# Patch embedding of a small vision model with the images as the stationary operand in plain float32

**Profiler page.** The page is one execution under the profiler, slowest core; times in us unless marked ns, Lnnn a source line. Parts: engine busy times, 40 slices in busy tenths (PEclk is TensorE's granted clock), DMA queues, the critical chain, the costliest instruction groups (busy, mean ns, idle before and its releaser), DMA issues. The chain is left out here.

```text
span 592.6 us, 7894 instructions
## 1 busy us (share of the span) xinstructions
PE 443.9 (75%) x2657; PEld 337.9 (57%) x2665; DVE 487.0 (82%) x698; ACT 378.5 (64%) x444; POOL 163.7 (28%) x197
## 2 busy tenths in 40 slices
PE   2467777778678777776765569999918879999994
PEld 2245455555455555554543359899916757666663
DVE  5479997999799979998877764346998998999996
ACT  2299979997899889994898873333114454334431
POOL 7000000000000000602133143333272466666665
PEclk9879998999799999998777869898966998999998
DMA  7969565546564656783000027878000000000001
GB/s 246 235 171 226 141 187 166 160 132 194 158 168 120 194 151 196 301 125 40 2 0 1 0 36 98 122 108 117 3 2 2 0 19 0 19 19 19 18 19 38
DMA packets 56571, 58.55 MB, mean 99 GB/s; under 512 B 6264, under 2 KB 53704, under 8 KB 56032
## 3 DMA queue, kind: packets, MB, share of 16 engines
q1 hardware_dynamic: 55600, 57.70, 41.0%
q10 hardware_dynamic: 944, 0.53, 0.3%
HBM read 55.79 MB, written 7.10 MB: 106 GB/s over the span
## 5 line engine op out<-in xcount | busy, mean ns | idle before, releaser
L1283 DVE TENSOR_TENSOR ring_lo<-arena,ring_hi 84x2048 fp32r<-84x2048 f32 x56 | 213.9, 3854 | 27.8 <-ACT ring_hi L1146 16.0
L1146 ACT ACTIVATE ring_hi<-arena 84x2048 fp32r<-84x2048 f32 x42 | 161.4, 3901 | 18.8 <-DMA arena<-in_x_dram 11.5
L1491 PE MATMUL ps<-ring_lo,w_hi 128*128 128x512 f32 x224 | 68.2, 427 | 53.1 <-DVE ring_lo L1283 53.0
L1485 PE MATMUL ps<-ring_hi,w_hi 128*128 128x512 f32 x224 | 91.1, 407 | 17.4 <-ACT ring_hi L1135 11.5
L1485 PE MATMUL ps<-ring_hi,w_lo 128*128 128x512 f32 x224 | 90.1, 402 | 0.0
L1491 PEld LDWEIGHTS ps<-ring_lo,w_hi 128*128 128x128 f32 x224 | 38.6, 192 | 82.4 <-DVE ring_lo L1283 77.1
L1584 PEld LDWEIGHTS ps<-arena 128*128 128x128 bf16 x1152 | 78.0, 173 | 2.4 <-issue 1.0
L1584 PE MATMUL ps<-arena 128*128 128x64 bf16 x1152 | 78.3, 231 | 0.0
L785 DVE COPY_PREDICATED arena<-arena,ps 128x512 f32<-128x512 int32 x99 | 72.1, 734 | 7.5 <-ACT arena L616 0.7
L1069 POOL MEMSET arena<- 64x1536 f32 x8 | 10.8, 1382 | 229.3 <-DVE ring_lo L1283 229.2
L951 PE MATMUL ps<-w_hi,ring_hi 128*128 128x512 f32 x132 | 59.6, 452 | 7.1 <-DVE arena L785 7.1
(11 more groups left out here) (177 smaller groups left out, 644.1 us busy)
## 6 DMA issues: line engine op xcount, KB each, us to landing
arena<-in_x_dram SPq DMA_DIRECT2D x192, 196.0 KB
arena<-toeplitz_copies SPq DMA_DIRECT2D x48, 192.0 KB, 7.3
toeplitz_copies<-toeplitz_rows SPq DMA_DIRECT2D x1, 4572.0 KB
out_dram<-h SPq DMA_DIRECT2D x14, 128.0 KB, 2.4
arena<-in_L_tok_W_dram SPq DMA_DIRECT2D x1, 1176.0 KB, 7.1
con<-in_constants_dram SPq DMA_DIRECT2D x1, 297.5 KB, 3.3
arena<-in_L_attn_W_proj_dram ACTq DMA_DIRECT2D x1, 256.0 KB, 6.8
arena<-in_L_attn_W_filt_dram ACTq DMA_DIRECT2D x1, 192.0 KB, 6.7
```

Of the source, the lines that this page charges most:

```text
L1146: act.activation(hi_chunk[0:ROWS, r], x_chunk[0:ROWS, u, :, k * CK:(k + 1) * CK], ACT.Copy).then_inc(high_parts_ready, 1)
L1283: dve.tensor_tensor(lo_chunk[0:ROWS, r], x_chunk[0:ROWS, u, :, k * CK:(k + 1) * CK], hi_chunk[0:ROWS, r].bitcast(F32), ALU.subtract).then_ ...
L1485: ins = pe.matmul(ps[:, u, :], w[:, a:a + HID], ring_hi[:, r, j * GT:(j + 1) * GT], start=(k == 0 and j == 0 and w is w_hi), stop=False)
L1491: ins = pe.matmul(ps[:, u, :], w_hi[:, a:a + HID], ring_lo[:, r, j * GT:(j + 1) * GT], start=False, stop=(k == NCK - 1 and j == CK - 1))
```

**Starting point.**

| What | us |
|---|---|
| median of 3 runs (594.74 to 596.39) | 596.02 |
| the profiled execution's own time | 594.35 |
| its span in the profile | 592.6 |
| VectorE busy (share of the span) | 487.0 (82%) |
| TensorE matmuls busy | 443.9 (75%) |
| ScalarE busy | 378.5 (64%) |
| GpSimd busy | 163.7 (28%) |
| first patch matmul starts at | 33.35 |
| first convolution matmul starts at | 347.55 |

**Reference program.**

```python
# x (64, 3, 224, 224), W (128, 2352), 8 x 8 patches of 28 x 28 pixels
patches = X.reshape(B, C, N_PATCHES, PATCH, N_PATCHES, PATCH)
patches = patches.transpose(0, 2, 4, 1, 3, 5).reshape(B, N_PATCHES * N_PATCHES, IN_D)
tokens = jnp.einsum('bpi,hi->bph', patches, W) + b
tokens = jnp.concatenate([cls, tokens], axis=1)
h = tokens * pos_embed[None, :, :]
...
# attention: X = layernorm(h); three long causal convolutions by FFT, each times a projection
x = jnp.einsum('btw,wvs->btvs', X, W_proj)
...
y = x[..., 0]
for i in range(STAGES):
    Fy = jnp.fft.rfft(y, axis=1)
    y = jnp.fft.irfft(Fy * Ff[None, :, :, i], n=n, axis=1) * x[..., i + 1]
h = h + y
...
# then a top-1 mixture of 16 experts with a capacity, on layernorm(h); h = h + its output
```

**Modification.** The patch stage works on units of two images (128 tokens), in four slots of raw images. For each of the 28 pixel columns there is one plain float32 matmul: the stationary operand is the raw image, 84 partitions by 128 columns at a stride of 28 elements, and 128 columns of unsplit patch weights stream past. The bias is an 85th row of the first of them. The tokens come out with the token on partitions, so the product with the position table writes rows; TensorE transposes them once, ScalarE and VectorE make the high and low parts from the transposed tokens, and norm, projection and the move of a unit run while the next unit is embedded. The expert weights are loaded and split during the patch stage into arrays of their own, and the Toeplitz copies are stored in six pieces between image loads. Convolution and experts stay as they were, but for the order in which a Toeplitz load spreads over partitions.

```diff
...
+UI = 2
+NU = B // UI
 GT = GI * TOK
 NG = B // GI
 XI = NP * IMG
-XG = GI * XI
+XU = UI * XI
+RAW = 4
...
-        arena = sb("arena", [P, 2 * XG + E * HID + HID])
-        ring_hi = sb("ring_hi", [P, 2, CK * GT], F32R)
-        ring_lo = sb("ring_lo", [P, 2, CK * GT], F32R)
-        w_hi = sb("w_hi", [P, PATCH * HID + 4 * HID], F32R)
-        w_lo = sb("w_lo", [P, PATCH * HID + 4 * HID], F32R)
+        arena = sb("arena", [P, RAW * XU + ST * HV * B + NT * HID + 3 * PARTS * G8 * B // 2])
+        w_f = sb("w_f", [P, PATCH * HID])
+        wp_hi = sb("wp_hi", [P, 4 * HID], F32R)
+        wp_lo = sb("wp_lo", [P, 4 * HID], F32R)
+        ew_hi = sb("ew_hi", [P, E * HID + E], F32R)
+        ew_lo = sb("ew_lo", [P, E * HID + E], F32R)
+        ring_hi = sb("ring_hi", [P, 2, GT + P], F32R)
+        ring_lo = sb("ring_lo", [P, 2, GT + P], F32R)
...
+        def load_unit(eng, u):
+
+            slot = u % RAW
+            for i in range(UI):
                 for c in range(C):
                     eng.dma_start(
-                        x_raw[c:ROWS:C, slot, i * XI:(i + 1) * XI].rearrange("p (h w) -> p h w", h=NP),
-                        x_src[g * GI + i, c]).then_inc(images_loaded[slot], 16)
-
-        X_LOADED = GI * C * 16
+                        raw[c:ROWS:C, slot, i * XI:(i + 1) * XI].rearrange("p (h w) -> p h w", h=NP),
+                        x_src[u * UI + i, c]).then_inc(images_loaded[slot], 16)
...
+            sp.wait_ge(bias_rows_set, 1)
+            for u in range(RAW):
+                load_unit(sp, u)
...
-            load_images(sp, 1, 1)
...
-                    sp.wait_ge(low_parts_ready, (i * 2 + u - 1) * NCK)
-                    load_images(sp, i * 2 + u, u)
...
+            for u in range(RAW, NU):
+                sp.wait_ge(units_embedded, u - RAW + 1)
+                load_unit(sp, u)
...
+            for pair in range(2):
+                sp.wait_ge(units_embedded, NU - 2 + 2 * pair)
+                for half in range(2):
+                    load_toeplitz(sp, 0, pair, half)
...
-            for u in range(2):
-                for k in range(NCK):
-                    n = u * NCK + k
-                    if k == 0:
-                        act.wait_ge(images_loaded[u], X_LOADED)
-                    if n >= 2:
-                        act.wait_ge(high_parts_used, n - 1)
-                        act.wait_ge(low_parts_ready, n - 1)
-                    act.activation(hi_chunk[0:ROWS, n % 2], x_chunk[0:ROWS, u, :, k * CK:(k + 1) * CK], ACT.Copy
-                                   ).then_inc(high_parts_ready, 1)
...
+            def high(u):
+                act.wait_ge(tokens_turned, u + 1)
+                if u >= 2:
+                    act.wait_ge(projected, u - 1)
+                act.activation(ring_hi[:, u % 2, 0:P], ps[:, TURN_BANK, u % 2 * P:(u % 2 + 1) * P], ACT.Copy
+                               ).then_inc(token_high_ready, 1)
+
+            def move(u):
+
+                act.wait_ge(scales_ready, u + 1)
+                act.wait_ge(projected, u + 1)
+                if u == 0:
+                    act.wait_ge(toeplitz_rows_stored, 16 * (1 + ST))
+                src = ps[:, PR_BANKS[u % 3], :].rearrange("p (s v) -> p s v", s=4)
+                sc = rs[:, u % SLOTS:u % SLOTS + 1]
+                for half in range(2):
+                    act.activation(xs_q[half * HV:(half + 1) * HV, :, :, 2 * u:2 * u + 1],
+                                   src[0:TOK, 0:ST, half * HV:(half + 1) * HV].unsqueeze(3), ACT.Copy, scale=sc[0:TOK])
+                act.activation(x3[0:TOK, u:u + 1, :], src[0:TOK, ST:ST + 1, :], ACT.Copy, scale=sc[0:TOK]
+                               ).then_inc(projections_moved_by_scalar, 1)
...
+            for u in range(1, NU + 2):
+                if u <= NU:
+                    deviation(u - 1)
+                if u >= 2:
+                    move(u - 2)
+                if u <= NU:
+                    high(u - 1)
...
-            def low(u, k):
-                r = (u * NCK + k) % 2
-                dve.tensor_tensor(lo_chunk[0:ROWS, r], x_chunk[0:ROWS, u, :, k * CK:(k + 1) * CK],
-                                  hi_chunk[0:ROWS, r].bitcast(F32), ALU.subtract).then_inc(low_parts_ready, 1)
-
-            def tokens(g, bank):
-                dve.wait_ge(low_parts_used, g * NCK + NCK)
-                dve.scalar_tensor_tensor(
-                    out=h_b[:, g].rearrange("p (b t) -> p b t", b=GI), in0=ps[:, bank, :].rearrange("p (b t) -> p b t", b=GI),
-                    scalar=b_col, in1=pos_t[:].unsqueeze(1).to_broadcast([P, GI, TOK]),
-                    op0=ALU.add, op1=ALU.mult).then_inc(tokens_ready, 1)
...
+            def embed(u):
+
+                dve.wait_ge(units_embedded, u + 1)
+                dve.tensor_tensor(h_unit(u), ps[:, EMBED_BANKS[u % 2], 0:HID], pos[:], ALU.mult).then_inc(tokens_ready, 1)
+
+            def low(u):
+                dve.wait_ge(token_high_ready, u + 1)
+                dve.tensor_tensor(ring_lo[:, u % 2, 0:P], ps[:, TURN_BANK, u % 2 * P:(u % 2 + 1) * P],
+                                  ring_hi[:, u % 2, 0:P].bitcast(F32), ALU.subtract).then_inc(token_low_ready, 1)
+
+            def move(u):
+
+                dve.wait_ge(scales_ready, u + 1)
+                dve.wait_ge(projected, u + 1)
+                if u == 0:
+                    dve.wait_ge(toeplitz_rows_stored, 16 * (1 + ST))
+                src = ps[:, PR_BANKS[u % 3], :].rearrange("p (s v) -> p s v", s=4)
+                sc = rs[:, u % SLOTS:u % SLOTS + 1]
+                for half in range(2):
+                    dve.tensor_scalar(xs_q[half * HV:(half + 1) * HV, :, :, 2 * u + 1:2 * u + 2],
+                                      src[TOK:P, 0:ST, half * HV:(half + 1) * HV].unsqueeze(3), sc[TOK:P], None, ALU.mult)
+                dve.tensor_scalar(x3[TOK:P, u:u + 1, :], src[TOK:P, ST:ST + 1, :], sc[TOK:P], None, ALU.mult
+                                  ).then_inc(projections_moved_by_vector, 1)
...
+            for u in range(1, NU + 2):
+                if u <= NU:
+                    embed(u - 1)
+                    dve.wait_ge(tokens_ready, u)
+                    variance((u - 1) % SLOTS, h_unit(u - 1), variances_ready)
+                if u >= 2:
+                    move(u - 2)
+                if u <= NU:
+                    dve.wait_ge(variances_ready, u)
+                    dve.wait_ge(deviations_ready, u)
+                    if u - 1 >= SLOTS:
+                        dve.wait_ge(projections_moved_by_scalar, u - SLOTS)
+                    scale((u - 1) % SLOTS, scales_ready)
+                    low(u - 1)
...
-            def two_groups(i):
-                for u in range(2):
-                    for k in range(NCK):
-                        r = (u * NCK + k) % 2
-                        n = i * (2 * NCK) + (u * NCK + k)
-
-                        pe.wait_ge(high_parts_ready, n + 1)
-                        for j in range(CK):
-                            for w in (w_hi, w_lo):
-                                a = (k * CK + j) * HID
-                                ins = pe.matmul(ps[:, u, :], w[:, a:a + HID], ring_hi[:, r, j * GT:(j + 1) * GT],
-                                                start=(k == 0 and j == 0 and w is w_hi), stop=False)
-                        ins.then_inc(high_parts_used, 1)
-                        pe.wait_ge(low_parts_ready, n + 1)
-                        for j in range(CK):
-                            a = (k * CK + j) * HID
-                            ins = pe.matmul(ps[:, u, :], w_hi[:, a:a + HID], ring_lo[:, r, j * GT:(j + 1) * GT],
-                                            start=False, stop=(k == NCK - 1 and j == CK - 1))
-                        ins.then_inc(low_parts_used, 1)
...
+            def embed(u, j0, j1):
+
+                slot = u % RAW
+                for j in range(j0, j1):
+                    rows = ROWS + 1 if j == 0 else ROWS
+                    ins = pe.matmul(ps[:, EMBED_BANKS[u % 2], 0:HID], raw[0:rows, slot, j:XU:PATCH], w_f[0:rows, j * HID:(j + 1) * HID],
+                                    start=(j == 0), stop=(j == PATCH - 1))
+                if j1 == PATCH:
+                    ins.then_inc(units_embedded, 1)
+
+            def turn(u):
+
+                pe.wait_ge(tokens_ready, u + 1)
+                if u == 0:
+                    pe.wait_ge(class_stored_by_row, 1)
+                if u >= 2:
+                    pe.wait_ge(token_high_ready, u - 1)
+                    pe.wait_ge(token_low_ready, u - 1)
+                pe.transpose(ps[:, TURN_BANK, u % 2 * P:(u % 2 + 1) * P], h_unit(u), ident).then_inc(tokens_turned, 1)
+
+            def project(out_, x_h, x_l, ready):
+
+                pe.matmul(out_, x_h, wp_hi[:], start=True, stop=False)
+                pe.matmul(out_, x_h, wp_lo[:], start=False, stop=False)
+                pe.matmul(out_, x_l, wp_hi[:], start=False, stop=True).then_inc(ready, 1)
+
+            def project_unit(u):
+
```

(222 more changed lines are left out.)

383 lines of the change are left out of this document (152 added, 231 removed).

**Estimate beforehand.** TensorE was to bound the patch stage: 6.7 us of passes plus 0.9 make 7.6 per unit, 243 for 32; with start 22 and tail 8, convolution begins 75 us earlier. 596 - 75 = 521, plus 4 for waits: 525 us, range 495 to 630.

**Outcome.** The edit cost 24.0% of the run time.

The changed kernel takes 738.72 us (738.64 to 739.14, 4 runs) against 596.07 us (594.74 to 596.39, 4 runs): 1.2405 times as long, 95% interval 1.2384 to 1.2426, or 143 us more.

The account below looks back on a forecast made before the run.

Parts of the forecast that it names:

- What VectorE and ScalarE give up: Patch stage: all image splitting, 112 big operations, goes; each engine keeps some 3 to 4 us per two images.
- The pass of 120 ns: Embedding matmuls: each plain float32 pass taken at 120 ns, so 56 passes are 6.7 us per unit.
- The sixteen transposes: Kernel before: float32 transposes of 128 columns start over 1.6 us, 107 ns apart, used to price a pass.
- the filter matmuls: Kernel before: twelve passes with 64 columns streaming take 115 ns each, used to price a pass.
- The third source: Kernel before: loads of 84 stationary columns at stride 28 run three in 0.37 us, about 120 ns each.
- The way to slower: Embedding: if strided 84-column loads set 120 ns, 128 columns need about 180; 10.9 us per unit, about 628 us; slower 0.23.
- Projection and transpose per unit: Patch stage, TensorE: 0.9 us per unit, estimated from patch matmuls that start 0.23 us apart.
- The rest of the sum: Whole kernel: start about 22 us, last unit's tail 8, convolution at 273, what follows unchanged; 521 plus 4 for waits.

**Why the prediction was wrong.**

It forecast 525 us (495 to 630) and a faster kernel; the kernel became slower, 738.7 us.

**Main cause.** Each embedding matmul runs as two passes, and in each TensorE reads 128 image columns that lie 28 elements (112 bytes) apart. Such a pass takes 229 to 231 ns at either clock. With neighbouring columns in their place (other columns than the reference wants) and nothing else changed but the fill of the bias row, a pass took 112 ns at full clock and the kernel 522.4 us: 216 us less than the changed kernel's 738.7, and 12% less than the kernel before. So the strided reading turned a gain of 73 us into a loss of 143.

The 216 us hold two effects that the strided reading has together. At the lower clock a pass of neighbouring columns takes 213 ns, hardly less than the 231; only at the full clock does it fall to 112. With neighbouring columns the granted clock was 0.94 over the stage, with strided ones 0.59. Had it stayed at the lower level, the neighbouring columns would have saved 18 ns in each of 1,792 passes, 32 us in all (an estimate from these distances).

**What VectorE and ScalarE give up: right.** The removal of the splitting freed both: VectorE's busy time fell from 487.0 to 310.6 us and ScalarE's from 378.5 to 172.1, and TensorE became the only limit of the stage. In the stage they worked 3.3 and 2.3 us per unit of two images; 3 to 4 had been put down for each.

**The pass of 120 ns: the step that failed.** It was the term of the sum that was mis-sized, by 1.9 times: 56 passes per unit were put at 6.7 us and took 12.9, so 32 units took 414 us instead of 215. None of its three sources could show the price of a strided matmul. The sixteen transposes (put at 107 ns apart, 109 from their starts) and the filter matmuls (put at 115, mostly 112) load neighbouring columns. The third source, loads of 84 columns at the right stride, belonged to transposes, and it was also misread: "three in 0.37 us" contains the length of the last load, 0.155 us, and their starts lie 109 ns apart, as with neighbouring columns. In a plain float32 matmul 84 columns at that stride took 152 ns.

**The way to slower: right in kind, too small.** It named the strided load as the danger and scaled those 120 ns to 180 for 128 columns, 628 us. The number it scaled was no price of the load. Per column the plain matmul pays 1.79 ns (229 / 128), which gives 150 ns for 84 columns, with 152 measured.

A row that bore on it was in the trace of the kernel before, in two plain float32 matmuls, two passes each. The first streams 512 neighbouring columns, the second 384 columns 12 bytes apart:

```profile
16.75 0.70 PE L1463 MATMUL ps<-arena 128*128 128x512 f32 x1
17.28 0.59 PE L1463 MATMUL ps<-arena 128*128 128x512 f32 x1
17.80 0.71 PE L1464 MATMUL ps<-arena 128*64 128x384 f32 x1
18.35 0.68 PE L1464 MATMUL ps<-arena 128*64 128x384 f32 x1
```

The second pass starts 534 ns after the first with 512 columns and 541 with 384: 1.04 ns per neighbouring column and 1.41 per strided one. (In the changed kernel's trace the same two take 433 and 540 ns, 0.85 and 1.41 per column.)

**Projection and transpose per unit: 0.9 us forecast, about 1.5 in the changed kernel** (463 us of the stage less 414, over 32 units, expert transposes and waits with it). The granted clock was 0.59 on average in the stage, mostly at the lower level of 0.5 (1.2 GHz). At that level the last two of the three projection matmuls of 512 columns start 0.43 us apart, against 0.23 at 1.0: about 0.6 us per unit, 19 us in all. A stream of passes at 229 ns was followed by the lower clock for most of the stage; with passes of 152 ns (84 columns), 118 (8 bytes apart) and 112 ns (neighbouring columns) the clock was 0.97, 0.93 and 0.89 between 60 and 200 us.

**The rest of the sum: right, in part by luck.** With the neighbouring columns the convolution began at 277.8 us, where 273 had been forecast, and the whole took 522.4 us where 521 plus 4 had been. Two misses cancel in it: at 112 ns for most of them the passes cost less than at 120, and the rest of a unit more than 0.9 us (the stage took 248 us, of which 1,792 times 112 ns are 201, which leaves 1.5 us per unit, with what the passes lost at the lower clock in it). In the changed kernel the start forecast at 22 us was 23.0, what follows the patch stage took 242.9 us against 245.1 before, and from the end of the last embedding pass to the first convolution matmul it took 7.9 us (486.1 to 493.99), forecast as 8.

**What fits all the plain matmuls.** An estimate from the runs: 234 ns for 128 columns 16 bytes apart are 1.83 ns for each step to new 16 bytes, and a pass takes the longer of two times, the sum of these steps or the time of the same pass with neighbouring columns (112 ns at full clock, 213 at the lower one). For 64 steps this gives 117 ns (118 measured), for 84 it gives 154 (152), for the 288 steps of 384 columns 12 bytes apart 527 (541). At the lower clock it gives 213 for 64 and for 84 steps (213 and 213 measured), and 234 for 128 (231 to 234).

The Trainium skill's page "SBUF — State Buffer", section "Door 1: The DMA port swizzle", says that SBUF is read in lines of 16 bytes, that accesses in the same line go at full speed from two per line on, and that each step to a new line is penalised. The runs bear that out: 112 ns per pass for four columns in a line, 118 for two, 234 for one, and the same again (229) at 112 bytes. The page adds that a stride of up to four float32 values is free; with exactly four the pass took 234 ns, so here the measurement decides.

**Left open.** Float32 transposes don't fit this. With 128 columns at the same stride of 28 elements and 84 streaming they started 118 ns apart, half of the price per column; with 84 columns and 128 streaming 109 apart, and with 85 columns 153 apart, the full price. No run tried why, nor what the 128 would take as neighbours. That the lower clock follows from the slow passes is seen only in that the two go together in the runs with embedding matmuls; no run set one without the other.

**What to carry to other kernels.**

Price a matmul from a row of the same kind: same type, plain or transpose, and the same distance between the columns of both operands; a transpose's row says nothing sure of a plain float32 matmul's strided reads. Read the price from start to start: the length of a short row of loads contains the last one's own duration, and here 109 ns looked like 120. Ask also which side sets the pace of a row: loads that run at the pace of 128 streaming columns don't show their own price.

Float32 columns should lie at most 8 bytes apart on either operand. At 12 bytes a column cost 1.41 ns, at 16 bytes and more 1.8. Where the source has them further apart, exchanging the operands doesn't help (749 us), and a pass that copies them side by side must be weighed against 0.9 ns per column and pass at the full clock (117 ns / 128), and much less at the lower one (18 ns / 128). A TensorE that is busy all the time at a low granted clock, with the same distance between starts at either clock, as here with 231 and 229 ns, is not held up by the clock in these passes: look at what they read.

**What was not expected of the hardware.**

- Distance of starts of a plain float32 pass, 84 partitions by 128 columns with 128 streaming: 112 ns for neighbouring columns, 118 at 8 bytes, 234 at 16 bytes, 229 at 112 bytes, 234 with the strided operand streaming. At the lower clock (0.5) the first two are 213 and the others stay at 231 to 234.
- Float32 transposes with columns 112 bytes apart, at a granted clock of 1.0: 118 ns for 128 columns with 84 streaming (140 at 0.5), 109 ns for 84 columns with 128 streaming, 153 ns for 85 columns with 128 streaming.
- The granted clock stayed mostly at 0.5 in a stage in which the profile shows TensorE busy all the time: 0.59 on average over 464 us with passes of 229 ns, 0.94 over 248 us with passes of 112.
